# Squares of a DLRM tower made on 128 partitions and moved by transfers, in place of squares made on 32 and 64

### What is the reference?

```python
e = stack([tbl_f[ids[:, f]] for f in range(32)], axis=1)          # 1024 x 32 x 64
# layer i: h is e in layer 0, the first half of layer 0's outputs in layer 1
z = einsum('bhd,bmd->bhmd', h, e).reshape(batch, H * M, 64)
out = relu(einsum('bcd,oc->bod', z, W[i]) + b[i][None, :, None])   # 128 outputs
# sums over d of layer 0's second half and of layer 1 go into the tower
h = concatenate([sums, dense_ctx], axis=1)
h = maximum(h @ W_top1 + b_top1, 0); h = maximum(h @ W_top2 + b_top2, 0)
y = h @ W_top3
```

### What does the change do?

The squares are no longer made from `x4` but in the gather buffer's shape, 128 partitions x 256 columns: in full, rounded, and VectorE's low part. Twelve transfers (the rounded part twice and the low part once, four groups each) then bring them into `squares_parts`, and TensorE waits for these. The squares' full part no longer shares memory with `relu1`. The step's low part of the squares stands after VectorE's sums of layer 1 rather than after a product of layer 0, and ScalarE's squares stand right behind the activation of layer 1.

```diff
+SQUARE_MOVES = 3 * GROUPS
+        squares_full = sb("squares_full", [128, PER_GROUP * DIM])
+        squares_high = sb("squares_high", [128, PER_GROUP * DIM], f32r)
+        squares_low = sb("squares_low", [128, PER_GROUP * DIM], f32r)
...
@@ GpSimd, gather(c) @@
+                    if not (isinstance(c[0], int) and c == (1, 0)):
+                        pool.wait_ge(squares_made, number(c) - 2)
...
@@ sync engine @@
+            def move_squares(c):
+                sp.wait_ge(squares_low_made, number(c))
+                if not is_one(c):
+                    sp.wait_ge(unit_used, count(order, c, "squares", 1))
+                w = PER_GROUP * DIM
+                for n, part in enumerate((squares_high, squares_high, squares_low)):
+                    for g in range(GROUPS):
+                        sp.dma_start(squares_parts[n * FIELDS:(n + 1) * FIELDS, g * w:(g + 1) * w].bitcast(f32),
+                                     part[g * FIELDS:(g + 1) * FIELDS, :].bitcast(f32)).then_inc(squares_in, 16)
...
             load_front((0, 1), 1)
+            move_squares((0, 1))
             store((1, 0))
...
-            sp.wait_ge(squares_made, 1)
             wait_stored((1, 0))
             load_x4((1, 0))
             load_front((1, 0), 0)
             load_front((1, 0), 1)
+            move_squares((1, 0))
             sp.wait_ge(first_made, len(FIRST))
             load_back((0, 1))
...
@@ sync engine, step(c) @@
-                    sp.wait_ge(squares_made, number(c) + 1)
...
                     load_front(ahead(c), 1)
+                    move_squares(ahead(c))
                 if exists(after(c)):
                     sp.wait_ge(unit_made, count(pairs, c, ("a", 3)))
                     load_back(after(c))
...
@@ VectorE @@
             def low_squares(c):
                 dve.wait_ge(squares_made, number(c))
-                dve.tensor_tensor(squares_parts[2 * FIELDS:, :], squares, squares_parts[0:FIELDS, :].bitcast(f32),
+                dve.tensor_tensor(squares_low[:, :], squares_full[:, :], squares_high[:, :].bitcast(f32),
                                   ALU.subtract).then_inc(squares_low_made, 1)
...
                 sums1(before(c))
+                if exists(ahead(c)):
+                    low_squares(ahead(c))
                 product(c, ("b", 2))
...
                     product(ahead(c), ("l0", 1))
-                    low_squares(ahead(c))
...
@@ TensorE, layer0(c) @@
-                pe.wait_ge(squares_low_made, number(c))
+                pe.wait_ge(squares_in, number(c) * (16 * SQUARE_MOVES))
...
@@ ScalarE @@
             def square(c):
-                act.wait_ge(x4_in, number(c) * (16 * GROUPS))
-                if is_one(c):
-                    act.wait_ge(first_used, first(1, ("l0", 1)))
-                else:
-                    act.wait_ge(unit_used, count(order, c, "squares", 1))
-                act.activation(squares, x4[0:FIELDS, :], ACT.Square)
-                act.activation(squares_parts[0:2 * FIELDS, :], x4[0:2 * FIELDS, :], ACT.Square).then_inc(squares_made, 1)
+                p = c[1]
+                act.wait_ge(gathered[p], (c[0] + 1) * (16 * PER_GROUP))
+                if not is_one(c):
+                    act.wait_ge(squares_in, (number(c) - 1) * (16 * SQUARE_MOVES))
+                act.activation(squares_full[:, :], gath[p][:, :], ACT.Square)
+                act.activation(squares_high[:, :], gath[p][:, :], ACT.Square).then_inc(squares_made, 1)
...
@@ ScalarE, relu_out1(c) @@
-                act.wait_ge(squares_low_made, number(c) + 2 if exists(ahead(c)) else CHUNKS - 1)
+                if not is_zero(c):
+                    act.wait_ge(summed1, number(c))
...
@@ ScalarE, step(c) @@
                 relu_out1(before(c))
+                if exists(ahead(c)):
+                    square(ahead(c))
                 high_part(c, ("b", 1))
-                if exists(ahead(c)):
-                    act.wait_ge(summed1, number(c))
-                    square(ahead(c))
                 high_part(c, ("b", 2))
```

More of the change, by code:

```diff
@@ L147, in dlrm_tower @@
         squares_low_made = sem("squares_low_made")
+        squares_in = sem("squares_in")
         unit_used = sem("unit_used")
@@ L540, in _ @@
                 first_product(h, unit)
+            low_squares((0, 1))
             product((0, 1), ("l0", 0))
             product((0, 1), ("l0", 1))
-            low_squares((0, 1))
             low_part((0, 1), ("l0", 0))
@@ L546, in _ @@
                 first_product(h, unit)
+            low_squares((1, 0))
             product((1, 0), ("l0", 0))
             product((1, 0), ("l0", 1))
-            low_squares((1, 0))
             low_part((1, 0), ("l0", 0))
@@ L756, in _ @@
                         .then_inc(first_front1_in[h], 16)
+            square((0, 1))
             for h in range(HALVES0):
@@ L771, in _ @@
             sums0((0, 0), 0, CHUNK)
-            square((0, 1))
             high_part((0, 1), ("l0", 0))
```

### Where does the old version spend its time?

One profiled execution on the slowest core, in us unless ns is written; L12 is line 12 of the kernel. 1 busy time (PEld: TensorE's weight loads), 2 busy tenths in 40 slices (PEclk: granted clock), 3 DMA queues, 4 the chain that ended last, 5 costly groups with the idle time before them and its releaser, 6 DMA issues.

```text
span 2032.2 us, 28187 instructions
## 1 busy us (share of the span) xinstructions
PE 2006.1 (99%) x6984; PEld 1311.7 (65%) x6984; DVE 1951.0 (96%) x977; ACT 1703.4 (84%) x3095; POOL 1672.0 (82%) x828
## 2 busy tenths in 40 slices
PE   7899999999999999999999999999999999999999
PEld 3566666666666666666666666666666666666664
DVE  4999999999999999999999999999999999999991
ACT  3888888888888888888888888888888888888872
POOL 2788988988988988988988988988988988988850
PEclk9899999999999999999999999999999999999999
DMA  8877877877877777777777777777777778777740
GB/s 202 185 160 160 174 168 162 173 168 160 174 167 164 170 166 165 172 166 166 171 166 166 171 166 165 171 166 165 169 168 166 169 167 166 168 166 169 167 94 0
DMA packets 122274, 330.19 MB, mean 162 GB/s; under 512 B 25873, under 2 KB 42417, under 8 KB 122258
## 3 DMA queue, kind: packets, MB, share of 16 engines
q1 hardware_dynamic: 112370, 318.96, 72.6%
q0 software_dynamic: 8192, 8.40, 2.1%
q10 hardware_dynamic: 1696, 2.64, 0.4%
HBM read 313.12 MB, written 16.78 MB: 162 GB/s over the span
## 4 chain that ended last, share of the span: by engine, by line
PE 98%; ACT 1%; DMA 1%; issue 0%; SPq 0%; POOL 0%; DVE 0%; DVEq 0%; POOLq 0%
PE acc L598 95%; PE acc L587 1%; PE h_a L672 1%; PE acc L672 1%; PE h_b L672 1%; DMA front<-x_twice 0%; ACT acc L730 0%; ACT h_b L711 0%; ACT high L692 0%; POOL gath L305 0%; DMA ids_sb<-in_ids 0%; DMA gath<-in_tables,rows_sb 0%; DMA x_twice<-gath 0%; ACT h_a L721 0%; PE acc L593 0%
## 5 line engine op out<-in xcount | busy, mean ns | idle before, releaser
L317 POOL TENSOR_TENSOR low<-cut,high 128x1024 fp32r<-128x1024 f32 x504 | 1193.9, 2402 | 240.2 <-PE acc L598 101.1
L692 ACT ACTIVATE high<-cut 128x2048 fp32r<-128x2048 f32 x378 | 725.3, 1919 | 153.5 <-DVE cut L479 139.6
L598 PE MATMUL acc<-whole,w_sb 128*128 128x512 f32 x1764 | 797.5, 592 | 0.0
L598 PE MATMUL acc<-high,w_high 128*128 128x512 f32 x1512 | 553.0, 447 | 10.0 <-ACT acc L730 8.5
L598 PEld LDWEIGHTS acc<-whole,w_sb 128*128 128x128 f32 x1764 | 333.2, 189 | 321.7 <-issue 302.0
L305 POOL DMA_INDIRECT gath<-in_tables,rows_sb x256 | 470.8, 1839 | 70.0 <-issue 63.2
L598 PE MATMUL acc<-high,w_low 128*128 128x512 f32 x1512 | 468.7, 391 | 0.0
L598 PE MATMUL acc<-low,w_high 128*128 128x512 f32 x1512 | 404.9, 390 | 0.0
L598 PEld LDWEIGHTS acc<-high,w_high 128*128 128x128 f32 x1512 | 280.8, 189 | 167.4 <-issue 113.2
L479 DVE TENSOR_TENSOR cut<-x,front 128x2048 f32<-128x2048 f32 x126 | 321.0, 2548 | 4.9 <-DMA front<-x_twice 4.9
L598 PEld LDWEIGHTS acc<-high,w_low 128*128 128x128 f32 x1512 | 284.5, 188 | 63.3
(11 more groups left out here) (62 smaller groups left out, 1176.0 us busy)
## 6 DMA issues: line engine op xcount, KB each, us to landing
front<-x_twice SPq DMA_DIRECT2D x504, 256.0 KB, 6.0
back<-x_twice SPq DMA_DIRECT2D x252, 512.0 KB, 8.4
x<-x_twice SPq DMA_DIRECT2D x252, 128.0 KB, 2.6
x_twice<-gath SPq DMA_DIRECT2D x256, 64.0 KB, 1.6
gath<-in_tables,rows_sb POOLq DMA_INDIRECT x256, 6.9
back<-x_twice SPq DMA_DIRECT2D x8, 256.0 KB, 9.5
front<-x_twice ACTq DMA_DIRECT2D x8, 128.0 KB, 5.8
front<-x_twice SPq DMA_DIRECT2D x8, 128.0 KB, 7.1
```

Source lines behind the costliest of these rows:

```text
L317: op = pool.tensor_tensor(l[:, e, :], made(c, unit)[:, e, :], h[:, e, :].bitcast(f32), ALU.subtract)
L598: last = pe.matmul(acc[:, cols], w, x[:, cols], start=start, stop=stop)
L692: act.activation(h[:, 0:n, :], made(c, unit)[:, 0:n, :], ACT.Copy).then_inc(high_made, 1)
```

### How long did it take before?

| | before |
|---|---|
| median of 3 runs | 2037.72 us (2036.93 to 2040.33) |
| the profiled execution's own time / its span | 2034.08 us / 2032.2 us |
| TensorE matmul busy | 2006.1 us (99%) |
| VectorE busy | 1951.0 us (96%) |
| ScalarE busy | 1703.4 us (84%) |
| GpSimd busy | 1672.0 us (82%) |
| granted TensorE clock, mean | 0.997 |
| transfers of queue q1 | 318.96 MB, 72.6% of 16 engines' span |

### What did the forecast say?

VectorE was taken to bound the loop before the change and TensorE after it. From 2037.7 us, minus 18 for TensorE's gaps, plus 4 for the start-up, came 2024 us, with 2014 to 2036 us in 8 of 10 cases.

### Did it help?

Run time stayed within half a per cent, up by 0.18%.

The changed kernel takes 2041.31 us (median of 20 runs, 2037.2 to 2044.93), the kernel before 2037.53 us (20 runs, 2033.28 to 2041.0). The ratio is 1.0018, 95% interval 1.0011 to 1.0025: slower by 0.2%, where a gain of 0.7% was forecast.

The account below looks back on a forecast made before the run.

Parts of the forecast that it names:

- VectorE sets the step, and TensorE has one gap per step to give back: In the loop, VectorE's back-to-back instructions set the step; TensorE loses about 0.29 us per step at layer 0's start.
- The low part takes about 0.42 us, 0.8 us less per step: VectorE's low part of the squares, cut from 1,024 to 256 elements per partition, at 1.04 ns an element.
- TensorE gives back only its gap, 62 x 0.29 = 18 us: In the loop, TensorE becomes the bound, so the gain is its layer 0 gap, 18 us, not VectorE's 0.8 us per step.
- The twelve issues have room in the loop: On the sync queue, twelve added issues cost about 5.9 us per step but fit, as squares are wanted some 20 us later.
- The start-up costs about 4 us: At the start, the twelve issues stand before the second and third chunk's loads, charged at about 4 us.
- The other side: Late start-up transfers and back loads hold VectorE's products, TensorE's gap stays, two delays of about 5 us: 2047 us; slower 0.09.

### Why was the prediction wrong?

The main cause: the low part of the squares was cut to a quarter, but put where GpSimd works on tensors in SBUF, and there it is held until GpSimd's instruction ends. It took 1171 ns on the mean (1325 ns the median) where its size asks for 0.41 us, so that VectorE's step did not get shorter: 63 steps took 1915.6 us after 1916.8 us before. With one operand taken from PSUM, which leaves size, place and transfers alone (but leaves the true low part out of the result), it took 409 ns and the kernel 2028.87 us instead of 2041.31 us. The start-up cost 6.1 us where 4 were forecast. So the loop gave back 1.2 us and not 18, and 2037.5 - 1.2 + 6.1 = 2042.4 us stands near the 2041.31 us measured.

- **VectorE sets the step, and TensorE has one gap per step to give back.** Right. With the operand from PSUM the gap at the start of layer 0 went from 15.2 us over 62 steps to 2.1 us, and the loop got 12.3 us shorter.
- **The low part takes about 0.42 us, 0.8 us less per step.** This is the step that failed. The 0.42 us were worked out from two rows by size, and they are right for the operation by itself: 0.41 us in the start-up, while GpSimd is idle. But VectorE's time of an operation with both inputs in SBUF also hangs on what GpSimd does beside it, and the change moved this one from behind a product of layer 0, where GpSimd gathers, to behind the sums of layer 1, where GpSimd makes one low part after another. In all 61 steps in which it started beside one, it ended 0.28 to 0.31 us behind that one's end, however much of it was left. The trace of before had the sign:

```profile
1002.51 9.44 POOL L317 TENSOR_TENSOR low<-cut,high 128x1024 fp32r<-128x1024 f32 x4
...
1011.31 2.78 DVE L479 TENSOR_TENSOR cut<-x,front 128x2048 f32<-128x2048 f32 x1
...
1016.22 2.28 DVE L479 TENSOR_TENSOR cut<-x,front 128x2048 f32<-128x2048 f32 x1
```

The first product of layer 0 reads `x4` and `front` in SBUF. It started while GpSimd's low parts ran to 1011.95 us, and took 2.78 us, where all products with an operand in PSUM took 2.28, as did the second product of layer 0 from the same two tiles, beside a gather.

- **TensorE gives back only its gap, 62 x 0.29 = 18 us.** Right in kind, too large: with the operand from PSUM the loop took 1903.3 us, 13.5 us less than before. The 0.29 us were read from one step; over all 62 the gap was 15.8 us in the kernel before, and 2.1 us of that stayed.
- **The twelve issues have room in the loop.** Right so far as the experiments go: the kernel with the PSUM operand has them all, and is faster by 0.36% (0.22% to 0.5%) than before. They took 7.5 us rather than the 5.9 us forecast (4.96 us for eight and 2.49 us for four), since an issue of these small transfers takes 0.62 us against 0.49 us for one of `front`. They have room only where they stand: in a kernel with the squares made 12 us later and the transfers behind the back loads, the last one landed 8.84 us after its issue in the step looked at, TensorE's weight loads waited 22.1 us for them in all, and the time was 2048.19 us.
- **The start-up costs about 4 us.** Right in kind, 6.1 us in size (2041.31 - 2035.18 us, with chunks 1 and 2 made as before). The mechanism was the one named: twelve issues and the wait for chunk 1's low part stand in front of chunk 2's store and loads, whose first load went out at 64.63 us after 53.46 us. That is read from the trace; the run took back the order of the squares together with the transfers.
- **The other side: late transfers in the start-up and late back loads, with TensorE's gap staying, 2047 us.** Half of it came true, the start-up and the gap; the back loads were not the reason, as they were no earlier in the kernel with the PSUM operand (5.2 us behind the product that frees their buffer at the median, after 4.2), and where they were earlier, at 1.1 us with chunks 1 and 2 made as before, the loop took the same 1915.7 us.

With the two sizes corrected and the hold absent, the sum would have been 2037.5 - 13.5 + 6.1 = 2030 us, near the 2028.87 us measured with the PSUM operand. As the 13.5 us are from that same kernel, this shows only that the loop and the start-up add up. The form of the sum stood; the 0.8 us of VectorE that the sum drew on were never free.

### What carries over to other kernels?

Before a VectorE operation is moved, look at where its inputs lie and what GpSimd does at the new place. Here a `tensor_tensor` with two inputs in SBUF, beside GpSimd's, cost about its own length and the rest of GpSimd's running instruction: the hold added about 0.9 us (1325 against 411 ns) and ate the 0.8 us that the smaller size had won. An operation of one kind that is longer at one place of the step than at others (here 2.8 against 2.28 us) is the sign to look for: the held time counts as busy, and the low part's group shows 0.0 us of idle time. And transfers that replace a write in place can have their price at the start, where the first loads stand behind them in the queue: here 6.1 us together with the order that came with them.

### What did the runs show of the hardware beyond that?

The traces suggest a hold the other way too, of GpSimd's gathers by VectorE. In the kernel after, VectorE and GpSimd at the end of a step:

```profile
1027.78 2.28 DVE L529 TENSOR_TENSOR low<-cut,high 128x2048 fp32r<-128x2048 f32 x1
1027.84 3.04 POOL L312 DMA_INDIRECT gath<-in_tables,rows_sb  x1 [0.30 <-issue]
```

The gather starts 0.06 us behind VectorE's low part, which has both inputs in SBUF, and ends at 1030.88, 0.82 us behind that low part's end at 1030.06; VectorE's next operation had started at 1029.98. The same holds throughout: of 239 gathers of this kernel that start beside a VectorE operation with two inputs in SBUF, 238 end 0.81 to 0.84 us behind its end, while the 14 that start with VectorE idle take 0.95 us at the median. In the trace of before the fourth gather of a step began just ahead of the end of the squares' low part (1019.62 against 1019.75 us), took 0.95 us, and ended 0.82 us behind it. The page's group of gathers there:

```profile
L305 POOL DMA_INDIRECT gath<-in_tables,rows_sb x256 | 470.8, 1839 | 70.0 <-issue 63.2
```

The four gathers of a step take (2316 - 1839) x 4 = 1.9 us more than before, nearly all of it in the fourth, which now meets a long low part (3.03 us at the median, after 0.94); in all it is 592.9 - 470.8 = 122.1 of the 135.1 us by which GpSimd's busy time rose. It did not set the time: in the kernel with one operand of the squares' low part from PSUM the gathers are as long, 2331 ns, and it took 2028.87 us. That the gather is held by VectorE's reads is inferred from these starts and ends, and was not tried by itself.
